# Attention value products of four heads in turns, a step counter that is never cleared, and a sum taken by the subtraction

## The edit

Three edits. The value products loop over groups of four heads, and inside over the chunks and then the four heads, so that successive matmuls go to different column groups. The semaphore of VectorE's steps is no longer cleared, and the memset that followed the clearing is gone. The gates' difference and its sum over the experts come from one instruction.

```diff
-        step_zero, exp_table = sb("step_zero", [1, 1]), sb("exp_table", [T, 1])
+        exp_table = sb("exp_table", [T, 1])
...
             def gate_softmax(C):
                 dve.wait_ge(lg_e_ready, C.at(1, 1))
-                link(nc.vector.tensor_tensor(gate_u[:, :], lg_e[:, 0, :], lg_e[:, 1, :], ALU.subtract))
-                link(nc.vector.reduce_sum(gate_sum[:, 0:1], gate_u[:, :], AX.X))
+                link(nc.vector.scalar_tensor_tensor(gate_u[:, :], lg_e[:, 0, :], 1.0, lg_e[:, 1, :], ALU.mult, ALU.subtract,
+                                                    accum_out=gate_sum[:, 0:1]))
...
             def iteration(A, B, C, D_):
 
-                dve.wait_ge(dve_step, count[0])
-                dve.sem_clear(dve_step)
-                count[0] = 0
-                step(nc.vector.memset(step_zero[:, :], 0.0))
                 for s in range(PAIRS):
...
             def attend(dst, heads, chunks):
 
 
-                for h in heads:
-                    row, col = QUAD * (h % QUADS), T * (h // QUADS)
-                    pairs = chunks(h)
-                    for n, (values, weights) in enumerate(pairs):
-                        last = nc.tensor.matmul(dst[row:row + QUAD, col:col + T], values, weights,
-                                                start=(n == 0), stop=(n == len(pairs) - 1))
+                for first in range(heads[0], heads[-1] + 1, QUADS):
+                    pairs = [chunks(h) for h in range(first, first + QUADS)]
+                    col = T * (first // QUADS)
+                    for n in range(len(pairs[0])):
+                        for q in range(QUADS):
+                            values, weights = pairs[q][n]
+                            last = nc.tensor.matmul(dst[QUAD * q:QUAD * q + QUAD, col:col + T], values, weights,
+                                                    start=(n == 0), stop=(n == len(pairs[0]) - 1))
                 return last
```

## The program it belongs to

```python
# cross-attention: 16 heads of 16
scores = einsum('bhsd,bhnd->bhsn', Q, K) / 4
topk_scores, topk_indices = top_k(scores, 32)
w = softmax(topk_scores)
context = einsum('bhsk,bhskd->bhsd', w, V[topk_indices])
# self-attention: the same with all 112 keys and no top_k
# gates of the experts
vals, idx = top_k(logits, 2)
w = softmax(logits with -inf where not among the two, axis=1)
y = t + einsum('te,ted->td', w, expert_outputs)
```

## Baseline

| | |
|---|---|
| median of 3 runs | 1197.64 us (1197.51 to 1197.73) |
| profiled execution | 1193.48 us, span 1191.7 us |
| TensorE matmul busy | 1087.3 us (91%), x8452 |
| VectorE busy | 1027.3 us (86%), x3175 |
| ScalarE busy | 802.7 us (67%), x1982 |
| GpSimd busy | 460.8 us (39%), x710 |
| mean granted TensorE clock | 0.961 |
| share of TensorE in the chain that ended last | 68% |
| cross value products (L849, z_ps) | 1536 records |
| self value products (L849, g) | 512 records |

### Profiler output for the unedited kernel

One profiled execution on the slowest core, in us unless ns is written; L12 is line 12 of the kernel. 1 busy time (PEld: TensorE's weight loads), 2 busy tenths in 40 slices (PEclk: granted clock), 3 DMA queues, 4 the chain that ended last, 5 costly groups with the idle time before them and its releaser, 6 DMA issues.

```text
span 1191.7 us, 25011 instructions
## 1 busy us (share of the span) xinstructions
PE 1087.3 (91%) x8452; PEld 885.8 (74%) x8452; DVE 1027.3 (86%) x3175; ACT 802.7 (67%) x1982; POOL 460.8 (39%) x710
## 2 busy tenths in 40 slices
PE   2667789999999999999999999999999999998797
PEld 2445568888878787878878787787878778777685
DVE  0199999999999999999999999999999999999410
ACT  1244478686777768686878768686878678675642
POOL 3022233434352624444352524344353525334223
PEclk8867799999999999999999999999999999999898
DMA  3033001010101000010101000010101010000000
GB/s 112 24 157 149 14 4 28 4 31 2 32 2 30 5 9 26 6 30 6 30 1 29 6 24 12 5 30 5 30 2 31 4 29 6 6 3 6 1 5 4
DMA packets 23678, 27.95 MB, mean 23 GB/s; under 512 B 14488, under 2 KB 20352, under 8 KB 23296
## 3 DMA queue, kind: packets, MB, share of 16 engines
q1 hardware_dynamic: 22240, 16.63, 5.1%
q10 hardware_dynamic: 1312, 9.73, 2.0%
HBM read 20.83 MB, written 1.84 MB: 19 GB/s over the span
## 4 chain that ended last, share of the span: by engine, by line
PE 68%; ACT 15%; DVE 9%; issue 5%; SPq 1%; DMA 1%; POOL 1%; ACTq 0%; POOLq 0%; DVEq 0%
PE y_ps L837 18%; PE g L765 14%; PE z_ps L765 10%; PE t_ps L823 7%; PE s_ps L765 6%; PE z_ps L849 6%; DVE topn L647 3%; DVE left L655 3%; ACT e_all L427 2%; PE g L807 2%; ACT hid L463 2%; ACT e_left L419 2%; ACT L582 2%; ACT L579 2%; DVE left L651 1%
## 5 line engine op out<-in xcount | busy, mean ns | idle before, releaser
L655 DVE MATCH_REPLACE8 left<-topn,left 128x375 f32<-128x375 f32 x672 | 353.5, 533 | 0.0
L647 DVE MAX8 topn<-left 128x8 f32<-128x375 f32 x672 | 344.6, 541 | 3.8
L331 POOL TENSOR_TENSOR e_all<-e_all,e_left 128x375 f32<-128x375 f32 x224 | 216.5, 988 | 110.4 <-ACT e_left L419 110.4
L837 PE MATMUL y_ps<-ew_s,hid 128*112 128x256 f32 x1024 | 238.9, 383 | 0.0
L837 PEld LDWEIGHTS y_ps<-ew_s,hid 128*112 128x112 f32 x1024 | 175.9, 178 | 39.7 <-issue 5.2
L402 ACT ACTIVATE pT<-t_ps 125x384 f32<-125x384 f32 x224 | 112.8, 504 | 124.8 <-PE t_ps L823 123.2
L324 POOL TENSOR_TENSOR nmax<-top,minus_one 128x2 f32<-128x2 f32 x112 | 21.4, 191 | 364.1 <-DVE top L641 362.4
L823 PEld LDWEIGHTS t_ps<-ident,e_all 128*125 128x125 f32 x672 | 99.1, 194 | 71.1 <-issue 61.1
L350 POOL TENSOR_TENSOR hid<-hid,gate_bc 128x448 f32<-128x448 f32 x128 | 141.3, 1139 | 27.5 <-ACT gate_bc L402 27.5
L641 DVE MAX8 top<-s_ps 128x8 f32<-128x375 f32 x224 | 114.4, 547 | 36.6 <-PE s_ps L765 34.1
L823 PE MATMUL t_ps<-ident,e_all 128*125 128x128 f32 x672 | 125.6, 297 | 18.5 <-ACT pT L402 17.2
(11 more groups left out here) (128 smaller groups left out, 1494.4 us busy)
## 6 DMA issues: line engine op xcount, KB each, us to landing
ew_s<-in_ew ACTq DMA_DIRECT2D x2, 4096.0 KB
ctxT_s<-in_ctxT SPq DMA_DIRECT2D x16, 375.0 KB, 3.4
qd_self<-qk_s SPq DMA_DIRECT2D x128, 14.0 KB, 1.8
qd<-attT SPq DMA_DIRECT2D x128, 14.0 KB, 1.8
x<-in_x SPq DMA_DIRECT2D x16, 112.0 KB, 2.3
x0T<-in_xT SPq DMA_DIRECT2D x16, 112.0 KB, 2.1
out_x<-xo SPq DMA_DIRECT2D x16, 112.0 KB, 1.9
wqkv_s<-in_wqkv SPq DMA_DIRECT2D x1, 768.0 KB, 5.0
```

What stands on the lines that cost most here:

```text
L331: nc.gpsimd.tensor_tensor(e_all[p][:, j, :], e_all[p][:, j, :], e_left[:, j, :], ALU.subtract)\
L647: found[j] = step(nc.vector.max(topn[:, j, :], left[p][:, j, :]))
L655: ins = nc.vector.match_replace(left[p][:, j, :], topn[:, j, :], left[p][:, j, :], LOWEST)
L837: last = nc.tensor.matmul(y_ps[0:T, 0:D], hid[:, e, c, :], ew2_s[:, e, c, :], start=False, stop=(e == NE - 1 and c == HC - 1))
```

## Expected

TensorE was taken to bound the stage through its cross value products, with VectorE deciding how much of the saving stays: about 1.2 us an iteration over sixteen sequences, 1197.64 - 19 = 1178.6, say 1179 us, range 1173 to 1188.

## On the chip

The kernel now needs 1.3% less time.

The changed kernel takes 1181.47 us in the median of four runs (1180.44 to 1185.87), against 1197.58 us before: a ratio of 0.9872, 95% interval 0.9848 to 0.9897. The forecast was 1179 us, range 1173 to 1188.

A forecast was written before the change was run, and what follows sets the result against it.

The forecast's parts named there:

- the cross products would run at the rate of the self-attention products: Cross value products on TensorE: changing column group as the self products do takes them from 42 to 28 ns a record.
- The saving of 1.34 us on TensorE a pass: Cross value products: 0.34 us off the 24-record part and 1.0 us off the 72-record part, each iteration.
- VectorE's waits limit what remains, 1.14 to 1.34 us a pass: VectorE's waits for scores: 0.34 us of the first and 0.80 us of the others go; an iteration loses about 1.2 us.
- the first wait: VectorE's 0.64 us wait for scores, behind the 24 products only; claimed to give 0.34 us.
- the third: VectorE's 0.46 us wait for scores, behind both parts of the cross products; claimed it can vanish.
- the clearing and the reduction shorten VectorE's path by 0.17 and 0.19 us: VectorE's path: clearing with memset saves about 0.17 us, reduction at the gates 0.19 us; part turns into waiting.
- the low end of its range: Whole kernel: 1173 us, if all of 1.34 us an iteration and most of VectorE's savings stay.
- The total of 19 us: Whole kernel: about 1.2 us an iteration over sixteen sequences, the drain too, is 19 us less.
- The other side: Cross products: returning to an open accumulation in another group costs 14 ns a record, 21 us more, 1219 us; slower 0.02.

## Review

### Why the prediction was right, and where its steps were off

The main cause of the measured outcome is the order of the cross-attention value products: in the long stretch of 72 records, successive matmuls that go to different groups of 32 columns take 27 ns a record, six in a row to one group 44 ns. With that order alone an undisturbed pass over a sequence takes 65.25 us, with the whole change 65.23 us, before 66.61 us; the kernel with the order alone took 1186.01 us (1178.43 to 1189.28), too scattered to tell it from the whole change. With the rest of the change alone the kernel took 1198.23 us beside 1197.79 us before.

**That the cross products would run at the rate of the self-attention products** was right. The 24 and 72 records took 0.78 + 1.94 us instead of 1.43 + 3.18. The reason given, the order over the column groups, holds too. Written without accumulation but in the old order, they stayed at 1.43 + 3.18 us, and the self products rose from 0.97 to 2.19 us when eight records in a row went to one group. Two groups in turns already gave the full rate, with 0.22 us more for each part. The Trainium skill, TensorE: Matmul & The Clock Gate, section Why this matters for your kernels, says that matmuls with a small M, the number of columns of the stationary operand, run concurrently when their outputs lie in distinct column groups. This trace agrees: 27 ns a record against 44 for the 72 records, and 30 against 68 for the 32 of the self products.

**The saving of 1.34 us on TensorE a pass** was too small: it is 1.89 us. I took 28 and 42 ns a record and left the fixed part of each stretch as it was. But the short part fell from 1.43 to 0.78 us, 0.65 us where I had 0.34, and the long one by 1.24 us where I had 1.0. The term that was mis-sized is the fixed part. As an estimate from the difference of the two stretches, a further record costs 36 ns before and 24 ns after, 12 ns less where I had 14, or 1.2 us for 96 records; the other 0.7 us comes off what a stretch pays once, about 0.56 us before and 0.20 after. The run with two groups in turns shows this part by itself: the same 24 ns, and 0.22 us more for each stretch.

**That VectorE's waits limit what remains, 1.14 to 1.34 us a pass** was right in kind, and the pass lost 1.38 us, just outside these bounds. Of its three waits for scores in a pass, 0.64, 0.34 and 0.46 us, one of 0.33 us is left, so about 1.1 us of them went. The steps in between came out otherwise: the first wait, of which I had left 0.30 us, is gone, since TensorE saved 0.65 us ahead of it and not 0.34, and the third, which I had let vanish, is the one that stays.

**That the clearing and the reduction shorten VectorE's path by 0.17 and 0.19 us** failed for the reduction in the steady passes. The fused instruction took 0.35 us and the reciprocal started 0.39 us behind its start, against 0.40 before. What was overlooked is GpSimd: the fused instruction ended 0.03 us behind one of GpSimd's additions (587.56 and 587.53 us), and near the end of the kernel, where no addition ran, it took 0.17 us and the reciprocal started after 0.21 us, the full 0.19 us less. What the clearing had given was spent a few microseconds later: the last gate instruction ends with GpSimd's addition (588.50 and 588.47 us in one pass), started earlier and took 0.70 us instead of 0.52. The Trainium skill, SBUF — State Buffer, section Who interferes with whom, says that a tensor_scalar of VectorE can run in a mode that needs the pair of ports shared with GpSimd, and then blocks until GpSimd's instruction is done, if that one came first; this trace agrees, with the two ends 0.03 us apart. The prediction had called these savings partly lost, and little of its sum for a pass rested on them (1.2 us, where the waits alone gave 1.14); the low end of its range did. With both of VectorE's edits and the old order of the products the kernel took 1198.23 us, as before.

**The total of 19 us** was 16.1 us (1197.58 to 1181.47), inside the range. That it came so near is in part luck: the saving of a pass was put at 1.2 us and is 1.38 where nothing disturbs it, and the sum took it sixteen times as if nothing ever did. In the profiled execution thirteen passes gave 12.0 us instead of 17.9, and the ends next to nothing; the other 4 us lie between the median of the kernel before and its profiled execution, which was that much faster.

TensorE now comes to the self-attention scores before the eight transfers of their queries have landed, and waits up to 1.5 us there in about half of the passes; and in one pass the granted clock fell to 0.50, the lower level of 1.2 GHz, 3.3 us lost. With half of these transfers left out the waits were gone, no fall came, thirteen passes took 849.39 us, 17.0 us less than before, and the kernel 1171.67 us beside 1182.81 us of the changed one. The changed kernel profiled again, with the waits and without a fall, took 850.91 us for them: so the waits cost about 1.5 us there, and the fall more. That the waits bring about the falls is not shown. The new wait was what the prediction overlooked; it can be read from the profile of before. There the eight transfers are issued from 588.38 us on, 5.04 us long, and the scores that need them began at 596.69 us; with 2.62 us from the last issue's start to its landing, as the chain of waits of the kernel after has it (592.87 to 595.49 us), they had landed about 1.2 us ahead, less than the 1.89 us that the products gave up.

**The other side**, that going back to an open accumulation in another group would cost as much again, did not come about: the products became faster by 1.89 us a pass, though each returns to an open accumulation.

What stays open is the fill and the drain. The changed kernel, profiled twice, reached its first cross product at 129.28 and at 123.10 us, the kernel before at 121.80; its four runs beside the kernel with half the transfers spread from 1178.06 to 1189.05 us. A difference of some microseconds there says nothing about the change. The granted clock differs there between executions: in two of them, whose first cross product came at the same time, the second came 4.3 us apart, with a mean clock of 0.60 and 0.83 from 132 to 162 us.

### What to carry to other kernels

Where matmuls fill only 32 of the columns, let successive ones go to different column groups, accumulate over the chunks in the outer loop, and compare ns per record between two products of the same tile size; a factor of 1.5 stood in this profile beside its remedy (42 and 28 ns in the chain of waits). When a stretch of one engine gets shorter, look for what ran beside it and just made it: here eight small transfers that had landed about 1 us ahead of their use. Before a few small instructions of VectorE are made fewer, look at what GpSimd runs beside them: here the last of them ended with GpSimd's addition, whether it started at 587.80 or at 587.95 us.

### What the runs showed of the hardware that I had not expected

- Records in a row to one column group cost most in short stretches. With six in a row, 24 records took 1.43 us (60 ns each) and 72 took 3.18 us (44 ns each); with eight in a row, 32 took 2.19 us (68 ns each). With two in a row it was 0.78 us for 24, 0.97 us for 32 and 1.94 us for 72 (33, 30 and 27 ns each).
- A scalar_tensor_tensor with a summed output on 112 x 8 elements took 0.17 us and a separate read of 0.08 us where GpSimd ran nothing. Begun while GpSimd added it took 0.35 us, and in one pass, begun at 917.72 us, 0.94 us; it ended 0.03 and 0.02 us behind one of GpSimd's additions.
- The granted clock fell to its lower level for about 7 us amid work of TensorE that had no other gap, behind idle gaps of 0.43, 0.91 and 1.28 us, and did not fall behind one of 1.53 us at 334 us of the kernel after.
